# The second attention rewritten in fp32, with half-array products and separate denominators

## The diff under test

The keys come feature-major straight from the product (`k_cols`: `Wk` stationary, features moving), so the scaling, fp16 splits and turns of the keys go. The squared norms of the keys are summed by small TensorE products with two columns (`k_sums`). Queries are still turned, now in fp32. The attention goes by 8 steps of two heads (a pair) and two key tiles. The similarity of one head uses 64 rows of the array, that of the other head the other 64. In the value product the values are stationary (64 columns, one half of the array for each head) and the probabilities move, so that the output comes feature-major and isn't turned. The column of ones goes: VectorE adds the probabilities of the four key tiles, TensorE sums them over partitions with a product of ones, and VectorE takes the reciprocal of 128x256 elements for each of four pairs. Five of the nine weight pieces are now cast by ScalarE, and these splits are moved ahead of the attention. Of the diff, the lines that are removed are left out below.

```diff
+    own.gate0 own.hidden/0 other.n2_turn own.hidden/1 own.out/0 own.hidden/2 other.lin1 set.split/0 own.out/1 own.hidden/3
+    own.out/2 other.lin2 own.hidden/4 own.out/3 set.split/1 other.n3_norm own.hidden/5 own.out/4 other.y_norm own.hidden/6
+    own.out/5 set.split/2 own.hidden/7 own.out/6 own.out/7 own.moe_back other.y_turn other.gate0 set.split/3 other.hidden/0
+    other.hidden/1 own.lat_norm other.out/0 other.hidden/2 own.lat_turn other.out/1 set.split/4 other.hidden/3 own.q_rows own.k_cols
+    other.out/2 own.k_squares other.hidden/4 other.out/3 own.q_unit/0 own.k_sums/0 own.q_turn/0 own.k_sums/1 own.k_norm
+    other.hidden/5 own.q_unit/1 other.out/4 own.v_rows/0 own.q_turn/1 own.v_rows/1 other.hidden/6 other.out/5
+    late.attn/0 other.hidden/7 other.out/6 other.out/7 other.moe_back late.attn/1 other.lat_norm other.lat_turn late.attn/2
+    other.k_cols other.k_squares other.k_sums/0 late.attn/3 other.k_sums/1 other.k_norm late.attn/4 other.v_rows/0 other.v_rows/1
+    set.split/5 late.attn/5 set.split/6 late.attn/6 set.split/7 late.attn/7 set.split/8 late.attn/8
+    late.wo set.spin/7 late.no_norm late.z_norm late.z_turn
...
+BY_VECTOR = 5
...
+        SIM = [bank(0, SA), bank(0, SB_), bank(0, TR)]
+        OWN_T = [bank(0, RS), bank(1, RS)]
+        WO_PS = [bank(1, SB_), bank(0, TR)]
...
+        def own_half(p):
+            return both(OWN_T[p // 2], p)
+
+        def den_of(p):
+            return one(bank(1, SA)) if p == PAIRS - 1 else both(bank(1, TR), p)
+
+        def dsum(p):
+            return (sc, pT)[p // 2][:, p % 2, :]
+
+        def rden(p):
+            return xb[:, p % 2, :]
+
+        def unit(s, i):
+
+            return 1 + 2 * s + i
+
+        def probs(s, i, j):
...
+                elif name == "k_cols":
+                    pe.wait_ge(feat_ready[h], 5)
+                    for b in range(2):
+                        for q in (2 * b, 2 * b + 1):
+                            last = mm(both(bank(h, (SA, SB_)[b]), q), W("Wk", q), feat[:, h, :], start=True, stop=True)
+                        last.then_inc(k_psum[h], 1)
+                elif name == "k_sums":
+
+                    pe.wait_ge(sqk_ready[h], k + 1)
+                    for q in (2 * k, 2 * k + 1):
+                        for t in range(NT):
+                            at = (q % 2 * NT + t) * 2
+                            last = mm(bank(h, (SA, SB_)[k])[:, at:at + 2], sqk[:, h, q, tile(t)], head_pick[:, :],
+                                      start=True, stop=True)
+                    last.then_inc(ksum_psum[h], 1)
+                elif name == "v_rows":
+                    pe.wait_ge(ssk_ready[h], k + 1)
+                    mm(bank(h, (SA, SB_)[k]), feat[:, h, tile(k)], W("Wv"), start=True, stop=True).then_inc(v_psum[h], 1)
                 elif name == "q_turn":
...
+                return to[i * D1:(i + 1) * D1, :]
+
+            def similarity(s):
+                hf, p = divmod(s, PAIRS)
+                pe.wait_ge(kT_ready[hf], p // 2 + 1)
+                for i in range(2):
+                    if unit(s, i) >= len(SIM):
+                        pe.wait_ge(exp_done, unit(s, i) - len(SIM) + 1)
+                for j in range(2):
+                    for i in range(2):
+                        last = mm(both(SIM[unit(s, i) % len(SIM)], j), rows_of_head(kT[:, hf, p, tile(j)], i),
+                                  rows_of_head(qT[:, p, :], i), start=True, stop=True)
+                        if j == 1:
+                            last.then_inc(sim_psum, 1)
+
+            def values_context():
+
+                pe.wait_ge(exp_done, 1)
...
+                    for i in range(2):
+                        if p % 2 == 0:
+                            mm(rows_of_head(OWN_T[p // 2], i), idle_src[:, 0:D1], idle_src[:, :], start=True, stop=False)
+                    for i in range(2):
+                        mm(rows_of_head(own_half(p), i), vc[:, 2 * p + i, :], both(pc, (2 * p + i) // HG),
+                           start=False, stop=False)
+
+            def values(s):
+                hf, p = divmod(s, PAIRS)
+                pe.wait_ge(v_ready[hf], NT)
+                pe.wait_ge(exp_done, unit(s, 1) + 1)
+                for j in range(2):
+                    for i in range(2):
+                        last = mm(rows_of_head(own_half(p), i), vt[:, 2 * hf + j, 2 * p + i, :], probs(s, i, j),
+                                  start=False, stop=(p % 2 == 1 and hf == 1 and j == 1))
...
+            def denominators(p):
+                if p in (1, 2):
+                    pe.wait_ge(rden_ready, p)
+                for i in range(2):
+                    g, own = divmod(2 * p + i, HG)
+                    mm(rows_of_head(den_of(p), i), own_rows[:, own, :], both(pc, g), start=True, stop=False)
+                pe.wait_ge(dsum_done, PAIRS + p + 1 if p < PAIRS - 1 else PAIRS)
+                for i in range(2):
+                    last = mm(rows_of_head(den_of(p), i), ones64[:, :], both(dsum(p), i), start=False, stop=(p < PAIRS - 1))
+                if p < PAIRS - 1:
+                    last.then_inc(den_psum, 1)
+
+            def last_pair():
+
+                s, p = STEPS - 1, PAIRS - 1
+                for i, j, ready, value in ((0, 0, exp_done, unit(s, 0) + 1), (0, 1, exp_done, unit(s, 0) + 1),
+                                           (1, 0, half_done, 1), (1, 1, exp_done, unit(s, 1) + 1)):
+                    pe.wait_ge(ready, value)
+                    den = mm(rows_of_head(den_of(p), i), ones64[:, :], probs(s, i, j), start=False, stop=(j == 1))
+                    if i + j == 2:
+                        den.then_inc(den_psum, 1)
+                    last = mm(rows_of_head(own_half(p), i), vt[:, KT - 2 + j, 2 * p + i, :], probs(s, i, j), start=False,
+                              stop=(j == 1))
+                last.then_inc(pv_done, 1)
+
+            def output_product(t, pairs):
+                for q in pairs:
+                    last = mm(WO_PS[t][:, 0:P], aT[:, q, tile(t)], W("Wo", q), start=(q == 0), stop=(q == PAIRS - 1))
+                return last
...
+                if name == "attn" and k == 0:
+                    pe.wait_ge(qT_ready, NT)
+                    pe.wait_ge(kc_ready, 1)
+                    pe.wait_ge(v_ready[OWN], 1)
+                    for g in range(GROUPS):
+                        for q in (2 * g, 2 * g + 1):
+                            last = mm(both(SIM[0], g), kc[:, q, :], qT[:, q, :], start=(q % 2 == 0), stop=(q % 2 == 1))
+                    last.then_inc(sim_psum, 1)
+                elif name == "attn":
+                    if k == 1:
+                        pe.wait_ge(v_ready[OWN], NT)
+                    similarity(k - 1)
+                    if k == 1:
                         pe.wait_ge(vc_ready, 1)
...
+                        pe.wait_ge(zeroed, 3)
+                        values_context()
+                    else:
+                        values(k - 2)
+                    if k in (7, 8):
+                        denominators(k - 7)
+                elif name == "wo":
+                    denominators(2)
...
+                elif name == "k_squares" and h == OWN:
+                    for b in range(2):
+                        act.wait_ge(kT_ready[h], b + 1)
+                        nc.scalar.activation(sqk[:, h, 2 * b:2 * b + 2, :], kT[:, h, 2 * b:2 * b + 2, :], ACT.Square)\
+                            .then_inc(sqk_ready[h], 1)
+                elif name == "v_rows" and h == OWN:
+                    act.wait_ge(v_psum[h], k + 1)
+                    copy(vt[:, h * NT + k, :, :].rearrange("p h d -> p (h d)"), bank(h, (SA, SB_)[k])).then_inc(v_ready[h], 1)
                 elif name == "q_turn":
                     act.wait_ge(qT_psum, k + 1)
...
+                    act.wait_ge(qks_col_ready, 1)
+                    copy(qT[:, :, tile(k)], bank(h, (RS, TR)[k]).rearrange("p (q s) -> p q s", s=P), qks_col[:, 0:1])\
                         .then_inc(qT_ready, 1)
...
+                if name == "attn" and k == 0:
+                    act.wait_ge(sim_psum, 1)
+                    act.wait_ge(shift_ready, 1)
+                    nc.scalar.activation(pc[:, :], SIM[0], ACT.Exp, bias=mb[:, :], scale=SIM_SCALE).then_inc(exp_done, 1)
+                elif name == "attn":
+                    s = k - 1
+                    hf, p = divmod(s, PAIRS)
+                    act.wait_ge(rnk_ready[hf], p // 2 + 1)
+                    if s >= SLOTS:
+                        act.wait_ge(pv_done, s - SLOTS + 1)
+                        act.wait_ge(dsum_done, s - SLOTS + 1)
+                    for i in range(2):
+                        act.wait_ge(sim_psum, unit(s, i) + 1)
+                        for j in range(2):
+                            at = (p * NT + j) * 2 + i
+                            last = nc.scalar.activation(probs(s, i, j), both(SIM[unit(s, i) % len(SIM)], j), ACT.Exp,
```

(127 more changed lines are left out.)

294 lines of the change are left out of this document (55 added, 239 removed).

## The computation

```python
q = latents @ Wq                                   # 8 heads of 64
kv_input = jnp.concatenate([x, latents], axis=1)   # x: context (32 rows); latents: 512 tokens
k, v = jnp.split(kv_input @ Wkv, 2, axis=-1)
# per head: q, k divided by their l2 norms, times q_scale, k_scale; sim = 8 * q k^T
# context keys masked; attn = softmax(sim); out = layernorm((attn @ v) @ Wo)
x = x + attention(...)
x = x + routed_experts(layernorm(x))               # 32 experts, top 6, and a shared one
```

## The kernel as it stood

| what | value |
|---|---|
| measured time, median of 2 runs | 147.37 us (147.25 to 147.49) |
| the profiled execution's own time / span of its slowest core | 146.64 / 144.9 us |
| TensorE matmul busy | 127.3 us (88%) |
| VectorE, ScalarE, GpSimd busy | 83.8, 66.9, 54.1 us |
| exponentials of the own similarity, 128x256, 32 of them | 16.2 us, mean 560 ns |
| context part of the second attention begins | 76.25 us |
| first idle product behind the attention | 111.40 us |

### One profiled run, no edit

One profiled execution on the slowest core, in us unless ns is written; L12 is line 12 of the kernel. 1 busy time (PEld: TensorE's weight loads), 2 busy tenths in 40 slices (PEclk: granted clock), 3 DMA queues, 4 the chain that ended last, 5 costly groups with the idle time before them and its releaser, 6 DMA issues.

```text
span 144.9 us, 2305 instructions; the slowest of 8 cores (142.7 to 144.9 us)
## 1 busy us (share of the span) xinstructions
PE 127.3 (88%) x806; PEld 94.9 (65%) x806; DVE 83.8 (58%) x282; ACT 66.9 (46%) x135; POOL 54.1 (37%) x80
## 2 busy tenths in 40 slices
PE   6949988998799869996798999999898779999993
PEld 2534735686489648745666787989695258688663
DVE  0476596688853957759966083122415659566651
ACT  2203341433341322556884698877746068833210
POOL 8452043913200110146192409786762306800000
PEclk9996899999999977999689999999999977999999
DMA  4899999600000000000000000000000000000001
GB/s 97 187 290 350 349 341 239 254 0 0 1 0 5 0 0 0 2 2 2 0 0 5 0 0 5 0 0 0 0 5 0 0 0 0 0 5 2 0 2 36
DMA packets 2382, 7.89 MB, mean 54 GB/s; under 512 B 577, under 2 KB 1394, under 8 KB 1986
## 3 DMA queue, kind: packets, MB, share of 16 engines
q1 hardware_dynamic: 2032, 7.64, 17.3%
q10 hardware_dynamic: 338, 0.10, 0.3%
HBM read 7.61 MB, written 0.13 MB: 53 GB/s over the span
## 4 chain that ended last, share of the span: by engine, by line
PE 44%; DVE 28%; POOL 13%; DMA 5%; issue 4%; ACT 3%; ACTq 1%; DVEq 0%
PE PS L501 4%; POOL s_gbuf L966 4%; POOL s_rstd L972 4%; PE PS L585 4%; DMA s_ctx_rows<-ctx 4%; PE PS L730 4%; PE PS L596 4%; DVE s_stat L1123 4%; PE PS L571 3%; PE PS L548 3%; PE PS L488 2%; POOL s_nnk L987 2%; DVE s_nrm L1138 2%; POOL s_gbuf L965 2%; DVE s_mv L1130 2%
## 5 line engine op out<-in xcount | busy, mean ns | idle before, releaser
L972 POOL TENSOR_TENSOR s_rstd<-s_ve,s_mhalf 128x2 f32<-128x2 f32 x14 | 9.9, 708 | 42.8 <-DVE s_ve L1133 42.6
L875 ACT ACTIVATE s_pr<-PS,s_shift,s_rnk 128x256 f32<-128x256 f32 x32 | 16.2, 560 | 5.6 <-PE PS L682 5.6
L627 PEld LDWEIGHTS PS<-s_vt,s_pr 128*128 128x128 f32 x128 | 15.8, 191 | 1.7 <-issue 0.9
L627 PE MATMUL PS<-s_vt,s_pr 128*128 128x65 f32 x128 | 16.4, 271 | 0.0
L1109 DVE TENSOR_SCALAR s_gbuf<-s_gbuf 128x512 f16<-128x512 f32 (+1 forms) x9 | 4.1, 460 | 15.9 <-POOL s_gbuf L966 15.9
L813 ACT ACTIVATE s_er<-PS,s_slab 128x256 f32<-128x256 f32 x16 | 7.5, 470 | 11.8 <-PE PS L571 11.8
L444 PE MATMUL PS<-s_idle_src 128*128 128x512 f16 x41 | 11.9, 428 | 1.2 <-DVE s_idle_src L1036 1.2
L1227 DVE SCALAR_TENSOR_TENSOR s_X<-PS,s_comb,s_X 128x128 f32<-128x128 f32 x32 | 9.6, 344 | 4.3 <-PE PS L585 4.1
L585 PEld LDWEIGHTS PS<-s_slab,s_er 128*128 128x128 f32 x64 | 9.5, 213 | 2.1 <-issue 1.2
L585 PE MATMUL PS<-s_slab,s_er 128*128 128x128 f32 x64 | 10.7, 294 | 0.0
L571 PE MATMUL PS<-s_feat,s_slab 128*128 128x256 f32 x32 | 10.4, 409 | 0.0
(11 more groups left out here) (229 smaller groups left out, 285.5 us busy)
## 6 DMA issues: line engine op xcount, KB each, us to landing
s_gbuf<-slab SPq DMA_DIRECT2D x1, 2176.0 KB, 17.4
s_slab<-slab SPq DMA_DIRECT2D x1, 1360.0 KB, 21.0
s_slab<-slab SPq DMA_DIRECT2D x1, 1024.0 KB, 12.9
s_slab<-slab SPq DMA_DIRECT2D x1, 768.0 KB, 9.9
s_RW<-rows SPq DMA_DIRECT2D x1, 532.0 KB, 8.5
s_slab<-slab SPq DMA_DIRECT2D x1, 516.0 KB, 10.7
s_slab<-slab SPq DMA_DIRECT2D x1, 275.5 KB, 5.7
s_X<-x SPq DMA_DIRECT2D x2, 128.0 KB, 4.4
```

Source lines behind the costliest of these rows:

```text
L627: last = mm(PV[g][t][:, h % HG * DV:(h % HG + 1) * DV], both(pr[:, n % SLOTS, :], j)[:, tile(t)], vt[:, 2 * kp + j, h, :], start=False, st ...
L875: last = nc.scalar.activation(both(pr[:, k % SLOTS, :], j), both(SIM[SIM_BANK[k]], j), ACT.Exp, bias=shift[:, :], scale=rnk[:, hf, t, hd:h ...
L972: g.tensor_tensor(rstd[:, s, :], ve[:, s, :], mhalf[:, 0:NT], ALU.pow).then_inc(rstd_ready[s], 1)
```

## Forecast, written ahead of the run

TensorE was taken as the attention's limit, busy 13.48 of 14.00 us. From 147.4 us, 5 came off for an earlier last exponential and 5.5 were added for a longer end: about 148; forecast 147.5, range 141.5 to 153.

## Measured

The edit cost 11.4% of the run time.

The changed kernel takes 163.96 us (median of 11 runs, 162.86 to 165.06), the kernel before 147.26 us (10 runs): a ratio of 1.114, 95% interval 1.110 to 1.118, some 16.7 us more. Some executions show one die at a lower clock and take some per cent longer; the ratios, and gains worked out from them, leave these out, while a median is that of all executions. The spans of the two profiled cores, 144.9 and 160.4 us, differ by 15.5.

What follows compares the result with a forecast made beforehand.

Steps and rivals of the forecast that it cites:

- the last exponential 5 us earlier: End of the attention's steady part: cheaper steps and an earlier start put the last exponential about 5 us earlier.
- an end 5.5 us longer: Behind the last exponential: the tail gives back 5 to 6 us, entered in the sum as 5.5.
- The halves of the array work at the same time: Attention step on TensorE: eight fp32 products on alternating halves cost 1.7 us, with changes between row and column halves about 2.0.
- The way to 160 us: Rival: halves don't overlap, a step costs 3.4 us, ones and context products double; about 160 us. Slower by over 2%: 0.33.
- The attention begins 1 to 2 us earlier: Ahead of the attention: the shorter chain of queries and keys lets it begin some 1 to 2 us earlier.
- Eight steps save 4.5 us: Attention on TensorE: steps of about 2.0 us replace 2.56 us for two heads over two key tiles, saving some 4.5 us.
- about 5 us of added work cancel against work that goes: Added key sums and denominators, about 5 us, roughly cancel against turns that go and the other half's last experts coming later.
- A reciprocal of 256 columns costs about 1.7 us: VectorE at the end: some 6.1 ns a column, from 166 ns for 2 columns and 252 for 16; four behind the last sum.
- The output product of the first two pairs comes about 3.5 us after the last exponential: End of the attention: this product waits for two reciprocals and two multiplications, about 3.5 us after the last exponential.
- the end is about 10 us instead of 4: From the last exponential through the last output product about 10 us; before, the norm began about 4 us after it.
- the 6.5 that the forecast left for it: Rest of the roughly 10 us end: first output product, last pair (eight of 0.43 us), one more reciprocal, last output product.

## Review

### Why the prediction was wrong

The forecast was 147.5 us (141.5 to 153), a near tie; the kernel takes 163.96 us, a ratio of 1.114 (1.110 to 1.118).

**The main cause** of the 16.7 us is the separate denominators at the end of the attention: sums of probabilities on VectorE, products with ones on TensorE, and four reciprocals of 128x256, which make the two engines wait for each other. With six idle products in a wait in the middle of the attention, which keep the clock up there, the ratio is 1.091; with the denominators taken out altogether as well it is 0.987, 15.2 us less. From the last exponential to the first idle product behind the attention it is 3.9 us before the change, 17.5 after it (16.8 to 16.9 on the other seven cores) and 3.0 without denominators. The second cause is 3.4 us of half clock in the middle. Both together are 18.6 us, more than the loss, as without them the kernel is 1.9 us faster than before.

The forecast was a sum of two terms, and both failed: the last exponential 5 us earlier, which came 1.9 us later (6.9 us off), and an end 5.5 us longer, which was 13.6 us longer (8.1 us off).

- *The halves of the array work at the same time, so a step of similarity and values takes about 2.0 us of TensorE.* Right: 1.06 and 0.91 us for four fp32 products each, against 1.7 for four in a row. The way to 160 us that the forecast named, halves that don't overlap, is not what happened; that the time is near is chance. The Trainium skill, TensorEngine Tiling (Array Packing), section Key Properties, says that tiles operate independently and that a change of tiling mode drains the engine. The trace agrees with the first by these numbers; the second would fit a block of 1.06 us where two times 0.43 is 0.86, but no run here isolates it.
- *The attention begins 1 to 2 us earlier.* Right in direction. On the slowest cores it is 74.47 instead of 76.25 us, but by the means of all eight cores 74.3 instead of 75.0, 0.7 us.
- *Eight steps save 4.5 us, and the last exponential ends about 5 us earlier.* Wrong: it ends 1.9 us later, at 109.42 instead of 107.53. Three things were missing. First, a step is not set by TensorE alone: four exponentials in 1.93 us and 0.45 us of waiting for the next similarity, which needs the PSUM banks that those exponentials free, make 2.38 us, against 2.66 for two items before. That saves 0.3 us a step and not 0.6. Second, the forecast let about 5 us of added work cancel against work that goes, and here it did not. In the attention now stand 1.95 us of the other half's last experts (76.20 to 78.15), the wait of 1.38 us and two blocks of key sums of 1.0 us each at full clock, 5.3 us together, while the turns of keys that went from this stretch took 0.9. At full clock the attention takes 31.8 us from context to last exponential, where 31.3 stood before; without denominators it takes 31.2. Third, the clock, for which the forecast had no term: TensorE waited 1.38 us for the other half's squared keys at 85.9, and the granted clock was 1.2 GHz instead of 2.4 from 89.8 to 96.6 us, while TensorE was busy again. Six idle products in that wait kept it at 2.4 GHz and gave back 3.4 us (ratio 1.091).
- *A reciprocal of 256 columns costs about 1.7 us, from those of 2 and 16 columns.* Right: 1.76 us. The Trainium skill, VectorE: DVE Perf Modes, section First, the fixed hardware budget, describes the reciprocal as an iterative divide with a repeat count of 8. The trace agrees in kind: 6.3 ns a column (1,755 less 252 ns over 240 columns), and 1.76 us where a copy of 256 columns takes 0.42.
- *The output product of the first two pairs comes about 3.5 us after the last exponential, and the end is about 10 us instead of 4.* This step failed: the product comes 10.3 us after it (119.69 less 109.42), and the end is 17.5 us. From that product on it is 7.2 us, near the 6.5 that the forecast left for it. So the order of the work was right, and what was left out are the waits ahead of the product. First, the reciprocals start later: VectorE was idle for 1.12 us until GpSimd released a weight cast, made the cast and then the two sums of the third pair (0.68 and 0.77 us), and began the first reciprocal 1.0 us after the exponential's end. Second, the denominators of the first three pairs share one PSUM bank, so that TensorE waits 3.85 us for the first reciprocal and 1.86 for the second, and VectorE waits 1.6 us for the products in between each time. A bank of its own for the second pair gave 4.2 us back (ratio 1.085), some of it through the clock. Third, in these waits the clock fell, to 1.2 GHz from 110.3 to 120.5 us. Idle products in the waits, with nothing else changed, gave 3.1 us (ratio 1.093).
- The pieces overlap and don't add up. Copies instead of the four reciprocals gave 6.6 us (ratio 1.069), part of it the clock, which then stays at 2.4 GHz in the end. Own bank and both sets of idle products together gave 7.9 us (ratio 1.060). One order in which the end can be taken apart is this, with the clock at 2.4 GHz from the second step on: 16.9 us as it is on most cores, 14.5 with idle products in the waits, 12.2 with the own bank instead (on the two cores whose clock stayed up), 8.9 with copies on top, 3.0 with no denominators. That is some 2.4 us of clock, 2.2 of the shared bank, 3.3 of reciprocals and 5.9 of sums, denominator products and the last pair behind them, by these differences; in another order the shares would differ. How the 5.9 us divide was not measured.

### What to carry to other kernels

A denominator that rides along as one more column of the value product, with the rows on the partitions, costs a reciprocal of a few columns (0.18 us here); the same sums laid out feature-major cost one of the full width (1.76 us), and that on the engine that stands last in the chain. When a change takes work out of the steady part and puts other work behind the last step, write the order of the two engines at the end, wait by wait, with what shares a PSUM bank, before adding the durations. And look at what the new waits do to TensorE's clock: here a wait of 1.38 us in the middle and the waits at the end cost about 3 us each through it, beyond their own length. Last, compare stretches on all cores before calling an earlier start a gain: here it differs by over 2 us from core to core of one execution.

### What the runs showed of the hardware

- The granted clock fell after a wait of 1.38 us, but only some 2.5 us after TensorE was busy again (busy from 87.3, clock 0.50 from 89.8), and it came back at 96.6. It cost the work that came after the wait, not the wait itself. The same wait on core 0 of the same execution brought no fall. Six idle fp16 products of 512 columns in the wait (1.46 us) kept the clock up on all eight cores, as 32 did in the three waits at the end.
- Idle products are free only as long as the wait they fill: with the reciprocals gone, 26 of them took all of the gain back (ratio 1.060 with and without reciprocals; 1.032 without the idle products at the end).
